# A two-layer graph attention network on one core: the finishing stage of the first layer, with the output bias, the two norms and the order of the work moved between engines

## The chip, the cores and the metric

The kernel runs on one core of a Trainium2 chip. The metric is device time in microseconds, from one launch of the program; lower is better. The core has five instruction streams that run side by side and meet only at semaphores: TensorE (PE in the profile, its weight loads as PEld), VectorE (DVE), ScalarE (ACT), GpSimd (POOL) and SyncE (SP, which issues all transfers here).

## The reference, cut to what matters

The input is x of shape (8, 2048, 256) in float32 and one adjacency matrix. The first layer is masked attention with 4 heads, whose result `ctx` is projected, added to x and normalised; the sum with x is normalised again. The second layer is a graph attention layer that reads this result.

```
out = ctx @ Wo.T + bo
out = out + x
out = (out - mean(out)) * rsqrt(var(out) + EPS) * gamma + beta
x = _layernorm(x + out)                  # x1, input of layer 1
q = (x @ W).reshape(B, N, H, D)          # layer 1 begins
e_src = einsum(q, a[:D]); e_dst = einsum(q, a[D:])
```

These lines, from `ctx @ Wo.T` to `e_dst`, are what the finishing stage computes.

## The kernel before, in words

The program (`program`, L1693) runs six stages one after the other: `prepare_weights`, `project_layer0`, `attend_layer0`, `finish_layer0`, `prepare_layer1`, `attend_layer1`. Each ends with a barrier of all engines. The change is in `finish_layer0` (L776 to L1104), with what it needs in `prepare_weights` and in the loads of `attend_layer1`.

`finish_layer0` goes over 16 halves: 8 batches, each cut into two halves of 1024 rows, held as 8 tiles of 128 rows by 256 columns (`TILES`), and in 4 chunks of two tiles (`CHUNKS`). For each half:

- SP loads the half of `ctx` (`load`, L837) and of `x` (L842), stores x1 (`store_x1`, L848) and stores the projected values with their column of ones (`store_v1`, L853) and the edge terms (L856). All its issues go through one queue in order, and each waits for its semaphore at the head of that queue.
- PE, in `front` (L941): per chunk four transposes of the context into PSUM (`turn`, L950) and four float32 products with `woT` (`project`, L960; a float32 product stands in the profile as two matmuls). In `back` (L970), once x1 of a half is there: 16 transposes of x1 (L978), then for each of 8 tiles two float32 products with the layer-1 weights `w1` (L985), 264 columns wide: 256 values and 8 edge columns. The order is `front(n+1)`, `back(n)`.
- ACT copies what PE leaves in PSUM: the turned context (L1010), the turned x1 (L1016), per tile the 8 edge columns (L1020) and the 256 values (L1021).
- POOL adds the bias to x for a whole half (`add_bo`, L899), adds beta to x for a whole half (`add_beta`, L909), and takes 1/sqrt(var + eps) for the 8 tiles after each of the two norms' statistics (`take_rstd`, L916 and L919).
- DVE does the rest (`residual`, `first_norm`, `second_norm`): adds the projection to x (L1058), takes statistics (L1043) and moments (L1047), subtracts the mean and multiplies by gamma (L1069, one instruction a tile), multiplies by 1/sqrt and adds x plus beta (L1077, one a tile), takes statistics and moments again, and normalises (L1090, one a tile). Its order is `residual(n)`, `first_norm(n)`, `second_norm(n)`, then the next half.

All engines but SP loop over pairs of halves with a hardware loop; buffers come in pairs, one for each half of a batch.

`prepare_weights` loads `W` into `w1` with one transfer (L142) and a row of `a` with the next (L143); DVE multiplies and reduces them into the 8 edge columns (L189, L196). `attend_layer1` loads 65 columns of values and ones a tile (L1325), which DVE multiplies by factors (L1503) and sums (L1521).

Of the kernel before, what the change touches and what calls it, by code (L numbers as in the profile page):

```python
# [17 lines left out]
P = 128  # L18
F = 256
# [3 lines left out]
DV = DH + 1  # L23
PAIRS = H // 2
# [41 lines left out]
class Scratch:  # L66


    def __init__(self, nc, B, N):
# [9 lines left out]
        self.v1 = nc.dram_tensor("v1_ones", [B, H, P, NT * DV], F32, kind="Internal")  # L79
# [5 lines left out]
class Constants:  # L85


    def __init__(self, nc, ctx, N):
# [4 lines left out]
        self.w1 = sb("w1", [P, FC, F + 2 * H], F32)  # L93
# [25 lines left out]
def prepare_weights(nc, c, w):  # L119

    with ExitStack() as ctx:
# [62 lines left out]
        def _(dve):  # L184
            dve.wait_ge(w1_loaded, 2 * DMA)
            heads = c.w1[:, :, 0:F].rearrange("p c (h d) -> p c h d", h=H)
            for s in range(2):
                for fc in range(FC):
                    last = nc.vector.tensor_tensor(  # L189
                        product[:, s, fc * H:(fc + 1) * H, :], heads[:, fc],  # L190
                        a_rows[:, s:s + 1, :].to_broadcast([P, H, DH]), ALU.mult)
            last.then_inc(product_ready, 1)
            dve.wait_ge(product_ready, 1)
            for s in range(2):
                for fc in range(FC):
                    nc.vector.tensor_reduce(c.w1[:, fc, F + s * H:F + (s + 1) * H],  # L196
# [579 lines left out]
def finish_layer0(nc, c, s, x, B, N):  # L776
# [3 lines left out]

    NT = N // P
    TILES = NT // 2
    CHUNKS = TILES // 2
    V1 = F + 2 * H
    with ExitStack() as ctx:
        sb, ps, sem = allocators(nc, ctx, "finish0")
        context = [sb(f"context_in{i}", [P, TILES, F], F32) for i in range(2)]
        x_in = [sb(f"x_in{i}", [P, TILES, F], F32) for i in range(2)]
        x_res = [sb(f"x_res{i}", [P, TILES, F], F32) for i in range(2)]
        x_out = [sb(f"x_out{i}", [P, TILES, F], F32) for i in range(2)]  # L790
        contextT = [sb(f"contextT{i}", [P, FC, 2, P], F32) for i in range(2)]
        outT = [sb(f"outT{i}", [P, CHUNKS, FC, 2, P], F32) for i in range(2)]
        v1 = [sb(f"v1_{i}", [P, H, TILES, DV], F32) for i in range(2)]
        edge = [sb(f"edge{i}", [P, TILES, 2 * H], F32) for i in range(2)]
        stats = sb("stats", [P, TILES, 6], F32)
        moments = sb("moments", [P, 2, TILES, 2], F32)
        var_eps = sb("var_eps", [P, 2, TILES], F32)
        rstd = sb("rstd", [P, 2, TILES], F32)
# [4 lines left out]
        loaded = [sem(f"loaded{i}") for i in range(2)]  # L803
# [3 lines left out]
        biased = sem("biased")  # L807
        added = sem("added")
        dve_step = sem("dve_step")
        stats_ready = sem("stats_ready")  # L810
        moments_ready = [sem(f"moments_ready{i}") for i in range(2)]
        shifted = sem("shifted")
        variance_ready = sem("variance_ready")
        held = sem("held")
        rstd_ready = [sem(f"rstd_ready{i}") for i in range(2)]
# [5 lines left out]
        ones_ready = sem("ones_ready")  # L821
        stored = [sem(f"stored{i}") for i in range(2)]
        x1_stored = [sem(f"x1_stored{i}") for i in range(2)]
        context_loaded = [sem(f"context_loaded{i}") for i in range(2)]
        sp_held = sem("sp_held")
        block = ctx.enter_context(nc.Block())
        STORES = 2

        @block.sync
        def _(sp):  # L830
            def load(b, i):

                rows = slice(i * TILES * P, (i + 1) * TILES * P)
                if not (isinstance(b, int) and b == 0):
                    hold(sp, turned, CHUNKS * (2 * b + i - 1), sp_held)
                at = s.ctx[bass.ds(b, 1), rows, :].rearrange("o (t p) f -> p (o t) f", p=P)
                sp.dma_start(context[i][:], at).then_inc(context_loaded[i], DMA)  # L837
                if not (isinstance(b, int) and b == 0):
                    hold(sp, biased, 2 * b + i - 1, sp_held)
                    hold(sp, shifted, 2 * b + i - 1, sp_held)  # L840
                at = x[bass.ds(b, 1), rows, :].rearrange("o (t p) f -> p (o t) f", p=P)
                sp.dma_start(x_in[i][:], at).then_inc(loaded[i], DMA)  # L842
# [886 lines left out]
```

## Time and profile before

| what | us |
|---|---|
| median of 3 runs | 4462.08 (4460.25 to 4472.93) |
| the profiled execution, its own time | 4468.19 |
| its span, first to last instruction | 4466.4 |
| first transfer of the finishing stage issued | at 2686.6 |
| last instruction on ACT of that stage | starts at 3170.5 |

The profile is one execution. A page of it gives busy time by engine; the timeline lists single instructions of an engine in order, joined where the same group repeats, with what ended an idle time in square brackets; the view by window gives busy time, granted TensorE clock (1.00 is 2.4 GHz, 0.50 is 1.2 GHz) and traffic for a stretch of time.

### The profile page before, as it was taken

To read this page: it belongs to the slowest core of one execution; us is meant where nothing else is said; L and a number is where in the kernel's file an instruction comes from. 1 tells how busy PE (TensorE), PEld (TensorE's weight loads), DVE (VectorE), ACT (ScalarE), POOL (GpSimd) and SP (SyncE) were. 2 spreads that over 40 slices of the span, in tenths; PEclk is the share of its full clock that TensorE was granted. 3 is DMA by queue.
4 is the path that set the end of the run, shared out by engine and by line. 5 is a ranking of instruction groups with operands and counts; after the bars stand their busy time and mean duration, and the time that the engine had idled before them with its cause. 6 is when DMAs were issued, how large, how long until landed. Compare 5 with 4: busy or idle time off the path is not lost. (4 is left out here: it accounts for less than half of the span.)

```text
span 4466.4 us, 151603 instructions
## 1 busy us (share of the span) xinstructions
PE 3774.9 (85%) x64084; PEld 3020.3 (68%) x64084; DVE 3939.4 (88%) x4546; ACT 2772.0 (62%) x3289; POOL 2350.4 (53%) x1014
## 2 busy tenths in 40 slices
PE   8889788888888888888888885776598889898986
PEld 4555566666666666666666664655498889898986
DVE  5666799999999999999999997999599889888986
ACT  3333466666666666666666661222398888898885
POOL 1111599999999999999999995444000000000000
PEclk9999899999999999999999997888799999999998
DMA  6776321221221212212212203444311221222121
GB/s 216 226 230 219 85 57 34 56 57 33 57 51 39 56 39 51 58 33 57 57 33 57 50 16 124 152 152 133 119 61 43 85 85 52 76 82 84 59 68 59
DMA packets 296749, 368.46 MB, mean 82 GB/s; under 512 B 89953, under 2 KB 257249, under 8 KB 290017
## 3 DMA queue, kind: packets, MB, share of 16 engines
q1 hardware_dynamic: 296160, 359.26, 26.9%
q8 instruction: 535, 8.77, 0.8%
q14 instruction: 54, 0.43, 0.0%
HBM read 222.37 MB, written 136.84 MB: 80 GB/s over the span
## 5 line engine op out<-in xcount | busy, mean ns | idle before, releaser
L645 ACT ACTIVATE attend_probs<-attend_probs,const_exp_bias 128x1024 f32<-128x1024 f32 x1024 | 1177.9, 1150 | 660.4 <-DVE attend_probs L678 656.5
L678 DVE SCALAR_TENSOR_TENSOR attend_probs<-attend_s_ps,layer_clip_mask 128x1024 f32<-128x1024 f32 x1024 | 1206.0, 1206 | 85.7 <-PE attend_s_ps L594 85.2
L1404 PE MATMUL attend_acc<-attend_high,attend_positive 128*128 128x65 bf16 x8192 | 1084.3, 197 | 111.2 <-DVE attend_negative L1489 80.7
L1404 PE MATMUL attend_acc<-attend_low,attend_positive 128*128 128x65 f16 x8192 | 1084.6, 196 | 19.6 <-issue 19.5
L1404 PE MATMUL attend_acc<-attend_high,attend_negative 128*128 128x65 bf16 x8192 | 1084.3, 196 | 9.2 <-issue 9.1
L1404 PE MATMUL attend_acc<-attend_low,attend_negative 128*128 128x65 f16 x8192 | 1083.9, 197 | 5.2 <-issue 5.2
L1436 ACT ACTIVATE attend_sign<-attend_src_row,attend_factors 128x2048 int8<-128x2048 f32 x512 | 987.6, 1989 | 120.4 <-DVE attend_positive L1484 104.4
L594 PE MATMUL attend_s_ps<-attend_q_high,attend_k_split 128*128 128x512 f16 x2048 | 799.6, 390 | 279.5 <-DVE attend_probs L678 213.4
L688 DVE TENSOR_TENSOR attend_rest<-attend_probs 128x1024 f16<-128x1024 f32 x512 | 965.2, 1885 | 0.0
L1404 PEld LDWEIGHTS attend_acc<-attend_high,attend_positive 128*128 128x128 fp8e4 x8192 | 823.6, 101 | 116.6 <-issue 114.5
L1404 PEld LDWEIGHTS attend_acc<-attend_low,attend_positive 128*128 128x128 fp8e4 x8192 | 813.1, 99 | 21.2 <-issue 21.1
L1404 PEld LDWEIGHTS attend_acc<-attend_high,attend_negative 128*128 128x128 fp8e4 x8192 | 814.3, 99 | 10.0 <-issue 9.9
L1404 PEld LDWEIGHTS attend_acc<-attend_low,attend_negative 128*128 128x128 fp8e4 x8192 | 816.7, 100 | 6.0 <-issue 6.0
L722 POOL TENSOR_TENSOR attend_rest<-attend_probs 128x1024 f16<-128x1024 f32 x320 | 725.6, 2279 | 151.6 <-ACT attend_probs L645 151.6
L594 PE MATMUL attend_s_ps<-attend_q_low,attend_k_split 128*128 128x512 f16 x2048 | 794.9, 388 | 0.0
L622 PE MATMUL attend_o_ps<-attend_values,attend_probs 128*128 128x64 f16 x6656 | 717.3, 197 | 0.0
L621 PE MATMUL attend_o_ps<-attend_values,attend_probs 128*128 128x65 f16 x6656 | 716.0, 195 | 1.3 <-DVE attend_rest L688 1.3
L624 PE MATMUL attend_o_ps<-attend_values,attend_rest 128*128 128x65 f16 x6656 | 713.5, 193 | 0.0
L621 PEld LDWEIGHTS attend_o_ps<-attend_values,attend_probs 128*128 128x128 bf16 x6656 | 632.2, 98 | 104.8 <-issue 9.4
L622 PEld LDWEIGHTS attend_o_ps<-attend_values,attend_probs 128*128 128x128 bf16 x6656 | 629.2, 99 | 103.2 <-issue 9.4
L745 POOL TENSOR_TENSOR attend_scaled<-attend_scaled 128x1024 f32<-128x1024 f32 (+1 forms) x256 | 662.3, 2587 | 15.1
L1374 POOL TENSOR_TENSOR attend_var_eps<-attend_moments,const_eps 128x8 f32<-128x8 f32 x16 | 8.0, 498 | 1232.3 <-DVE attend_moments L1595 1232.3
(120 smaller groups left out, 7103.3 us busy)
## 6 DMA issues: line engine op xcount, KB each, us to landing
attend_src_row<-src_rows SPq DMA_DIRECT2D x32, 1024.0 KB, 5.4
v_split<-project_v_out SPq DMA_DIRECT2D x32, 520.0 KB, 3.0
v_whole<-project_v_sum SPq DMA_DIRECT2D x32, 520.0 KB, 4.8
attend_values<-v_split SPq DMA_DIRECT2D x32, 520.0 KB, 6.9
attend_whole<-v_whole SPq DMA_DIRECT2D x32, 520.0 KB, 8.2
v_ones<-finish_v SPq DMA_DIRECT2D x16, 1040.0 KB, 7.4
attend_values<-v_ones SPq DMA_DIRECT2D x32, 520.0 KB, 3.3
project_x_in<-in_x SPq DMA_DIRECT2D x32, 512.0 KB, 5.8
```

Of the source, the lines that this page charges most:

```text
L594: mm = nc.tensor.matmul(s_ps[u % S_RING][:, kt, :], k_split[hh][:, key:key + P], q[hh][:, g * QG:(g + 1) * QG], start=half == 0, stop=half ...
L621: nc.tensor.matmul(to[:, 0:DV], w_high, v[:, 0, :], start=kt == 0, stop=False)
L622: nc.tensor.matmul(to[:, 0:DH], w_high, v[:, 1, 0:DH], start=False, stop=False, skip_group_check=True)
L624: mm = nc.tensor.matmul(to[:, 0:DV], w_rest, v[:, 0, :], start=False, stop=last)
L645: nc.scalar.activation(probs[u % P_RING][:], probs[u % P_RING][:], ACT.Exp, bias=c.exp_bias[:], scale=SCALE).then_inc(probs_ready, 1)
L678: nc.vector.scalar_tensor_tensor(out=probs[u % P_RING][:], in0=s_ps[u % S_RING][:], scalar=-RAW_CLIP, in1=c.clip_mask[:, KT * j:KT * (j + ...
L688: nc.vector.tensor_tensor(rest[u % P_RING][:], p[:], p[:].bitcast(BF16)[:, :, 1::2], ALU.subtract).then_inc(rest_dve, 1)
L722: nc.gpsimd.tensor_tensor(rest[u % P_RING][:], p[:], p[:].bitcast(BF16)[:, :, 1::2], ALU.subtract).then_inc(rest_pool, 1)
L745: nc.gpsimd.tensor_tensor(scaled[:, 0:width, :], scaled[:, 0:width, :], scaled[:, width:2 * width, :], ALU.add).then_inc(pool_step, 1)
L1374: nc.gpsimd.tensor_tensor(var_eps[k][:], moments[k][:, :, 1], c.eps[:, 0:TH], ALU.add).then_inc(variance_ready, 1)
L1404: mm = nc.tensor.matmul(to[:, side * DV:(side + 1) * DV], matrices[side][:, j2, cols], part[:, side, j, :], start=first, stop=False, skip_ ...
L1436: nc.scalar.activation(sign[u % S_RING][:, j2, :], src_row[h % 2][:], ACT.Sign, bias=factors[h][:, MINUS_DST, j:j + 1], scale=-1.0).then_i ...
```

## The change

The output bias is no longer added to x by POOL: DVE splits `bo` once into three bfloat16 parts in three rows of a tile (`split_bo`), and PE adds them to each projection with one bfloat16 product of a matrix of ones a tile. The two normalisations become ACT activations with a scale and a shift for each row, one a tile; POOL makes the shift (`-mean * rstd`) beside 1/sqrt. DVE is left with three instructions over a whole half (`shift_x`: x + beta; `gain`: times gamma; `add_x`: their sum) beside the residual additions and the statistics. The edge terms stand between the values of each head in `w1` (66 columns a head), so ACT copies a tile with one instruction and POOL picks the edge terms out for a half (`copy_edges`). The stored values are 67 columns a head and tile; layer 1 loads all 67 and uses the last 65. x has three buffers instead of two, `outT` one instead of two. The hardware loops of the stage are written out, and `back` runs two halves behind (`front(n+1)`, `back(n-2)`).

```diff
 # prepare_weights: W in two transfers, into 66 columns a head
-            sp.dma_start(c.w1[:, :, 0:F], w["W"].rearrange("(c p) f -> p c f", p=P)).then_inc(w1_loaded, DMA)
+            for fc in range(FC):
+                sp.dma_start(c.w1[:, fc, :, 2:VW], w["W"][fc * P:(fc + 1) * P, :].rearrange("p (h d) -> p h d", h=H)
+                             ).then_inc(w1_loaded, DMA)
...
 # finish_layer0, SP
+            def load(n):
+                if n >= 2:
+                    sp.wait_ge(turned, CHUNKS * (n - 1))
+                sp.dma_start(context[n % 2][:], rows(s.ctx, n)).then_inc(context_loaded[n % 2], DMA)
+                if n >= 3:
+                    sp.wait_ge(mid_ready, n - 2)
+                sp.dma_start(x_in[n % 3][:], rows(x, n)).then_inc(x_loaded[n % 3], DMA)
...
+            for n in range(2):
+                load(n)
+            for n in range(HALVES):
+                if n + 2 < HALVES:
+                    load(n + 2)
+                if n >= 2:
+                    store_x1(n - 2)
+                if n >= 3:
+                    store_v1(n - 3)
...
 # POOL
+            def take_rstd(n, norm):
+                i = n % 2
+                pool.wait_ge(moments_ready[norm], n + 1)
+                if n >= 1:
+                    pool.wait_ge(shift_ready[norm], n)
+                nc.gpsimd.tensor_tensor(minus_mean[norm][:], moments[norm][i][:, :, 0], minus_one[:], ALU.mult)
+                nc.gpsimd.tensor_tensor(var_eps[norm][:], moments[norm][i][:, :, 1], c.eps[:, 0:TILES], ALU.add
                                         ).then_inc(variance_ready, 1)
...
+                nc.gpsimd.tensor_tensor(rstd[norm][i][:], var_eps[norm][:], c.minus_half[:, 0:TILES], ALU.pow
+                                        ).then_inc(rstd_ready, 1)
+                pool.wait_ge(rstd_ready, count[0] + 1)
+                nc.gpsimd.tensor_tensor(shift[norm][i][:], minus_mean[norm][:], rstd[norm][i][:], ALU.mult
+                                        ).then_inc(shift_ready[norm], 1)
...
+            for n in range(HALVES + 1):
+                if n < HALVES:
+                    take_rstd(n, 0)
+                if n >= 3:
+                    copy_edges(n - 3)
+                if n >= 1:
+                    take_rstd(n - 1, 1)
...
 # PE
                 def project(k):
+                    if n >= 1:
+                        pe.wait_ge(added, CHUNKS * (n - 1) + k + 1)
                     for t in range(2):
+                        nc.tensor.matmul(o_ps[k][:, t, :], ones[:], bo_rows[:], start=True, stop=False)
+                        if t == 0:
+                            pe.wait_ge(turned_copied, CHUNKS * n + k + 1)
                         for fc in range(FC):
                             mm = nc.tensor.matmul(o_ps[k][:, t, :], contextT[k % 2][:, fc, t, :],
+                                                  c.woT[:, fc, :], start=False, stop=fc == FC - 1)
...
+            front(0)
+            for n in range(HALVES + 2):
+                if n + 1 < HALVES:
+                    front(n + 1)
+                if n >= 2:
+                    back(n - 2)
...
 # ACT
+            def first_norm(n, t):
+                i = n % 2
+                if t == 0:
+                    act.wait_ge(shift_ready[0], n + 1)
+                nc.scalar.activation(x_res[i][:, t, :], x_res[i][:, t, :], ACT.Identity,
+                                     bias=shift[0][i][:, t:t + 1], scale=rstd[0][i][:, t:t + 1]).then_inc(normed, 1)
...
+            for n in range(HALVES + 2):
                 for k in range(CHUNKS):
+                    if n + 1 < HALVES:
+                        copy_context(n + 1, k)
+                    if 2 <= n:
+                        for t in range(2):
+                            second_norm(n - 2, 2 * k + t)
                 for k in range(CHUNKS):
+                    if n >= 2:
+                        copy_out(n - 2, k)
                 for t in range(TILES):
+                    if n >= 2:
+                        copy_v1(n - 2, t)
+                    if n < HALVES:
+                        first_norm(n, t)
...
 # DVE
+            def shift_x(n):
+                dve.wait_ge(added, CHUNKS * (n + 1))
+                nc.vector.tensor_tensor(x_in[n % 3][:], x_in[n % 3][:],
+                                        c.beta[:].unsqueeze(1).to_broadcast([P, TILES, F]), ALU.add
+                                        ).then_inc(shifted, 1)
+
+            def gain(n):
+                i = n % 2
+                dve.wait_ge(normed, TILES * (n + 1))
+                nc.vector.tensor_tensor(x_res[i][:], x_res[i][:],
+                                        c.gamma[:].unsqueeze(1).to_broadcast([P, TILES, F]), ALU.mult
+                                        ).then_inc(scaled, 1)
...
+                nc.vector.tensor_tensor(x_mid[i][:], x_res[i][:], x_in[n % 3][:], ALU.add).then_inc(mid_ready, 1)
...
+            split_bo()
+            for n in range(HALVES + 1):
+                if n < HALVES:
+                    residual(n)
+                    aggregate(n, 0)
+                    shift_x(n)
+                if n >= 1:
+                    gain(n - 1)
+                    add_x(n - 1)
+                    measure_mid(n - 1)
+                    aggregate(n - 1, 1)
...
 # attend_layer1
-        values = [sb(f"values{i}", [P, NT, DV], F32) for i in range(2)]
+        rows = [sb(f"value_rows{i}", [P, NT, VW + 1], F32) for i in range(2)]
+        values = [t[:, :, 2:VW + 1] for t in rows]
```

The residual of a half is as before (four additions of 128x512 from PSUM and 8 statistics), but reads x itself. `second_norm` is like `first_norm`, from `x_mid` to `x_out`, with `shift_ready[1]`. `copy_context`, `copy_out` and `copy_v1` are the copies of L1010, L1016 and L1021, the last 264 columns wide.

## Rows read from the trace of the kernel before

**Rows 1.** Busy time by stretch; columns: PE, PEld, DVE, ACT, POOL, granted clock, DMA, GB/s.
```profile
2746.90:3137.80 390.90, 267.94 (x1279) 226.49 (x1277) 354.98 (x809) 106.88 (x314) 167.32 (x80) 0.85 0.42 136
```

**Rows 2.** Timeline of DVE, one half in the middle of the stage.
```profile
2819.61 2.47 DVE L1058 TENSOR_TENSOR finish_x_res<-finish_proj_ps,finish_x_res 128x512 f32<-128x512 f32 x4
2822.12 2.71 DVE L1043 BATCH_NORM_STATS2 finish_stats<-finish_x_res 128x6 f32<-128x256 f32 x8
2824.99 0.64 DVE L1047 BATCH_NORM_AGGREGATE finish_moments<-finish_stats 128x2 f32<-128x6 f32 x8 [0.16 <-DVE finish_stats L1043]
2825.70 7.57 DVE L1069 SCALAR_TENSOR_TENSOR finish_x_res<-finish_x_res,finish_moments,const_gamma 128x256 f32<-128x256 f32 x8
...
2842.22 6.76 DVE L1090 TENSOR_SCALAR finish_x_out<-finish_x_out,finish_moments,finish_rstd 128x256 f32<-128x256 f32 x8 [2.12 <-POOL finish_rstd L919]
2848.90 0.68 DVE L1058 TENSOR_TENSOR finish_x_res<-finish_proj_ps,finish_x_res 128x512 f32<-128x512 f32 x1
```

**Rows 3.** Timeline of DVE, the last half.
```profile
3143.92 3.30 DVE L1069 SCALAR_TENSOR_TENSOR finish_x_res<-finish_x_res,finish_moments,const_gamma 128x256 f32<-128x256 f32 x8
...
3156.16 2.67 DVE L1090 TENSOR_SCALAR finish_x_out<-finish_x_out,finish_moments,finish_rstd 128x256 f32<-128x256 f32 x8 [2.10 <-POOL finish_rstd L919]
```

**Rows 4.** Timeline of POOL, the same half in the middle.
```profile
2825.71 0.20 POOL L916 TENSOR_TENSOR finish_var_eps<-finish_moments,const_eps 128x8 f32<-128x8 f32 x1 [8.43 <-DVE finish_moments L1047]
2825.99 1.71 POOL L919 TENSOR_TENSOR finish_rstd<-finish_var_eps,const_minus_half 128x8 f32<-128x8 f32 x1
2827.67 4.53 POOL L909 TENSOR_TENSOR finish_x_out<-finish_x_in,const_beta 128x2048 f32<-128x2048 f32 x1
```

**Rows 5.** Timeline of PE, the same half: back, then front of a later one.
```profile
2819.75 3.76 PE L978 MATMUL finish_turn_ps<-const_ident,finish_x_out 128*128 128x128 f32 x16 [8.63 <-DVE finish_x_out L1090]
...
2831.65 1.04 PE L950 MATMUL finish_turn_ps<-const_ident,finish_context_in 128*128 128x128 f32 x8
2833.08 1.99 PE L960 MATMUL finish_proj_ps<-const_woT,finish_contextT 128*128 128x256 f32 x8 [0.39 <-ACT finish_contextT L1010]
...
2837.51 3.62 PE L960 MATMUL finish_proj_ps<-const_woT,finish_contextT 128*128 128x256 f32 x16
```

**Rows 6.** Busy time by stretch around that half, columns as in rows 1.
```profile
2819.70:2823.30 3.60, 3.55 (x16) 3.19 (x17) 3.57 (x8) 1.76 (x3) 0.00 (x0) 0.50 0.69 230
2823.30:2831.60 8.30, 8.30 (x33) 6.86 (x33) 8.07 (x19) 3.69 (x15) 5.81 (x3) 0.85 1.03 328
2831.60:2841.20 9.60, 9.13 (x49) 7.57 (x47) 8.27 (x27) 2.69 (x6) 1.54 (x3) 1.00 0.23 72
...
2852.60:2860.00 7.40, 7.40 (x34) 6.21 (x34) 7.21 (x19) 3.69 (x15) 4.92 (x3) 0.97 1.03 325
```

**Rows 7.** Timeline of PE in layer 0's attention: 512-column products at full clock.
```profile
2630.38 0.38 PE L594 MATMUL attend_s_ps<-attend_q_low,attend_k_split 128*128 128x512 f16 x1
2630.60 0.38 PE L594 MATMUL attend_s_ps<-attend_q_high,attend_k_split 128*128 128x512 f16 x1
```

**Rows 8.** Groups by line, layer 1: DVE over a half; then ACT's norms (timeline).
```profile
L1573 DVE SCALAR_TENSOR_TENSOR attend_work<-attend_work,attend_x 128x2048 f32<-128x2048 f32 x16 | 36.6, 2285 | 2.0 <-ACT attend_work L1442 2.0
...
4457.54 4.04 ACT L1447 ACTIVATE attend_work<-attend_x,attend_shift,attend_rstd 128x256 f32<-128x256 f32 x8 [6.35 <-DVE attend_shift L1601]
```

**Rows 9.** Groups by line, ACT's copies in the finishing stage: busy, mean ns, idle before.
```profile
L1021 ACT COPY finish_v<-finish_v_ps 128x256 f32<-128x256 f32 x128 | 48.7, 381 | 0.0
L1016 ACT COPY finish_outT<-finish_turn_ps 128x512 f32<-128x512 f32 x64 | 37.4, 586 | 220.6 <-PE finish_turn_ps L978 220.5
```

**Rows 10.** Timelines of PE and DVE at the stage's start, and of ACT at its end.
```profile
2692.22 1.97 PE L950 MATMUL finish_turn_ps<-const_ident,finish_context_in 128*128 128x128 f32 x8 [17.46 <-DMA finish_context_in<-context]
...
2703.09 0.69 DVE L1058 TENSOR_TENSOR finish_x_res<-finish_proj_ps,finish_x_res 128x512 f32<-128x512 f32 x1 [1.03 <-PE finish_proj_ps L960]
...
3170.47 0.38 ACT L1021 COPY finish_v<-finish_v_ps 128x256 f32<-128x256 f32 x1
```

**Rows 11.** Timeline of SP's queue in the weights stage: the load of W.
```profile
2.77 0.47 SPq L142 DMA_DIRECT2D const_w<-in_L_gnn_W  x1
```

More of the change, by code:

```diff
@@ L829, in _ @@
         @block.sync
         def _(sp):
[L831 to L842, printed above, removed]
@@ new lines, in _ @@
+            for n in range(2):
[7 more added lines that the diff above has]
+                    store_v1(n - 3)
+            for n in range(HALVES - 2, HALVES):
+                store_x1(n)
+            for n in range(HALVES - 3, HALVES):
+                store_v1(n)
+            for i in range(2):
+                sp.wait_ge(x1_stored[i], B * DMA)
+                sp.wait_ge(v1_stored[i], B * DMA)
+                sp.wait_ge(edge_stored[i], B * DMA)
@@ L886, in _ @@
         @block.gpsimd
         def _(pool):
[L888 removed]
+            nc.gpsimd.memset(ones[:], 1.0)
+            nc.gpsimd.memset(minus_one[:], -1.0)
             for i in range(2):
[L890 to L901 removed]
@@ L922, in half @@
[L922 to L937 removed]
+                last = nc.gpsimd.memset(v1[i][:, :, :, VW:VW + 1], 1.0)
@@ L939, in _, with front @@
+            for n in range(HALVES - 2, HALVES):
+                copy_edges(n)
         @block.tensor
         def _(pe):
-            def front(b, i):
-                half = 2 * b + i
-                pe.wait_ge(context_loaded[i], DMA * (b + 1))
+            def front(n):
+                i = n % 2
+                pe.wait_ge(context_loaded[i], DMA * (n // 2 + 1))
                 def turn(k):
-                    if k >= 2:
-                        pe.wait_ge(turned_copied, CHUNKS * half + k - 1)
+                    count = CHUNKS * n + k
+                    if count >= 2:
+                        pe.wait_ge(turned_copied, count - 1)
+                    if k < 2 and n >= 4:
+                        pe.wait_ge(out_copied, CHUNKS * (n - 3) - 1 + k)
@@ new lines, in second_norm @@
+            def second_norm(n, t):
+                i = n % 2
+                if t == 0:
+                    act.wait_ge(shift_ready[1], n + 1)
+                    if n >= 2:
+                        act.wait_ge(x1_stored[i], DMA * (n // 2))
+                        act.wait_ge(out_turned, CHUNKS * (n - 1))
+                last = nc.scalar.activation(x_out[i][:, t, :], x_mid[i][:, t, :], ACT.Identity,
+                                            bias=shift[1][i][:, t:t + 1], scale=rstd[1][i][:, t:t + 1])
+                if t == TILES - 1:
+                    last.then_inc(out_ready, 1)
@@ L1037, in _ @@
         @block.vector
         def _(dve):
-            def take_moments(half, norm, source):
-                if norm == 0 and not (isinstance(half, int) and half == 0):
-                    dve.wait_ge(moments_ready[1], half)
-                for t in range(TILES):
-                    last = nc.vector.bn_stats(stats[:, t, :], source[:, t, :])
-                last.then_inc(stats_ready, 1)
-                hold(dve, stats_ready, 2 * half + 1 + norm, held)
-                for t in range(TILES):
-                    last = nc.vector.bn_aggr(moments[:, norm, t, :], stats[:, t, :])
-                last.then_inc(moments_ready[norm], 1)
@@ L1084, in second_norm @@
-            def second_norm(b, i):
-                half = 2 * b + i
-                G = x_out[i]
-                dve.wait_ge(moments_ready[1], half + 1)
-                dve.wait_ge(rstd_ready[1], half + 1)
-                for t in range(TILES):
-                    last = nc.vector.tensor_scalar(G[:, t, :], G[:, t, :], moments[:, 1, t, 0:1],
-                                                   rstd[:, 1, t:t + 1], ALU.subtract, ALU.mult)
-                last.then_inc(out_ready, 1)
-            residual(0, 0)
```

367 lines of the change are left out of this document (169 added, 198 removed).

## The prediction, made before the changed kernel was run

> **What bounds the kernel now.** The page gives busy shares over all six stages and says nothing of one, so I read the finishing stage by itself. In its middle DVE is busy 355 of 391 us and PE 268, at a granted clock of 0.85 [rows 1]. DVE's timeline shows the period: the additions of one half start at 2819.61 and of the next at 2848.90, 29.3 us, with one hole of 2.12 us in which DVE waits for POOL's reciprocal root [rows 2]. PE's timeline shows the other side: before it can turn x1 it has waited 8.6 us for DVE's last instruction [rows 5], and ACT does little. So DVE sets this stage, 16 halves at 29.3 us.
>
> DVE is not slow by its own work alone. Eight L1069 take 7.57 us and eight L1090 take 6.76 us in the middle [rows 2], but 3.30 and 2.67 us in the last half [rows 3], where POOL has no large addition left. The difference, 4.3 and 4.1 us, is one POOL addition of 128x2048, 4.53 us, which begins among the L1069 and takes its normal time while DVE stands [rows 4]. The same happens with the bias at L1090. Without POOL's two additions the period would be 29.3 - 8.4 = 20.9 us.
>
> **The change on each engine, for one half.** I go engine by engine, because the stage becomes the slowest of them or the chain between them.
>
> DVE: four additions 2.47, twice statistics 2 x 2.71, twice moments with the short wait ahead of them 2 x 0.80 [rows 2]; L1069, L1077 and L1090 go. The three new instructions over 128x2048 with two SBUF inputs are not in this stage; layer 1 has that shape at 2.29 us [rows 8], and 8 tiles of L1069 at 3.30 are the far end [rows 3]. I take 2.29, the same shape. Sum 2.47 + 5.42 + 1.60 + 6.87 = 16.4 us.
>
> ACT: 16 norms of 128x256. Layer 1 does eight in 4.04 us, 0.5 each, the last 0.1 of each under the next [rows 8]; so 8.1. Eight copies of 128x512 at 0.59 are 4.7; eight of 264 columns at about 0.38 are 3.0 [rows 9]. Sum 15.8 us at most.
>
> POOL: two chains of four tiny instructions, three at 0.20 and one at 1.71 [rows 4], 2.4 us each, and one copy of the edge terms, 128x64 (between 0.2 and 4.53/32 + 0.2; nothing waits for it but a store). Both large additions leave.
>
> PE, front: now from 2831.65 to 2837.51 + 3.62 = 2841.13, 9.5 us, of which 0.39 is a wait for ACT's first copy [rows 5]. Added are 8 bias products of 256 columns in bfloat16. Products of 512 columns in 16 bits start 0.22 us apart at full clock [rows 7], so 0.11 each, 0.9 us; the upper end is 0.22 each, if the float32 weight load behind each is not hidden. ACT now ends the last half with a norm ahead of that first copy, which adds some 0.15 to the wait. Front: 10.5 us. PE, back: the products with w1 take 7.4 us at a clock of 0.97; the 16 transposes before them take 3.6 us at 0.50, straight after the idle time [rows 6]. Without idle time they run at the front's rate, 0.11 us each, 1.8, and about 0.4 for the hand-over of two buffers with ACT: 2.2. Back: 9.6 us. PE: 20.1 us.
>
> DMA: about 4.3 MB a half; 328 GB/s were moved in a full stretch [rows 6], so 13 us. It stays hidden, though the third load of x waits in SP's queue for `mid_ready`, ahead of the store of x1: in my table below that wait ends 5 us into a PE round, before x1 is ready at 8.
>
> So **PE becomes the bound**, at 20.1 us, if nothing late stands in front of it. I checked the late ones in a table of one round of `front(n+1)`, `back(n-2)`, with time 0 at its start. ACT copies at 0.9 and then goes copy, two norms, copy: 1.6 us a chunk against PE's 2.4, so x1 of n-2 is complete at 8.0, before PE turns it at 10.5. In the back ACT needs 0.38 + 0.5 us for each tile, a copy and a norm, against PE's 0.92. DVE starts `gain(n-1)` at 0, when ACT has finished its norms, and has the moments at 8.0; POOL's shift is there at 10.5, and ACT asks for it in the next round, 10 us later. DVE's additions for n+1 end at 10.5, its moments at 14; ACT asks 20 us later. DVE then idles some 4 us. Nothing but PE sets the round.
>
> What held DVE up can turn round: POOL's small instructions now meet three DVE instructions of 2.29 us with two inputs in SBUF, as L1069 has. Two bounds: L916 takes its 0.20 us beside L1069 [rows 4], so POOL may lose nothing; or each of a chain's four instructions waits for one DVE instruction to end, as DVE waited for POOL's, 9 us. In the steady round even that is inside the slack of 10. In the filling, where chains are on the path, I take 2 us, near the row, and keep 2 to 6 for the range. The Trainium skill has a rule that speaks for the upper bound, and so against the change (SBUF — State Buffer, "Who interferes with whom"): a VectorE instruction with two SBUF inputs and a GpSimd instruction that reads SBUF lock each other out for a whole instruction, whichever comes first. By that rule the sum would be some 4 us longer. The trace agrees where POOL came first (4.3 us lost by L1069), and shows no case where DVE did for this long.
>
> **The sum.** Filling: PE starts at 2692.2 as before, the first half's additions end at 2704 [rows 10]. From there by the table: moments of half 0 at 2706, shift at 2709 to 2711, norms by 2715; DVE is busy with half 1 until 2718, then `gain(0)`, `add_x(0)`, statistics, moments until 2726, shift 2729; DVE's additions for half 2 at 2726 release `front(3)`, which ends at 2737; `back(0)` ends at 2747. Then 12 rounds with both front and back: 12 x 20.1 = 241, to 2988. Then three rounds of back alone: ACT's 8 norms, 4.0 and 0.9 of waiting, with PE idle, then back at a partly lowered clock, 3.6 + 7.4: 16 us each, 48. End at 3036. Before, ACT's last copy starts at 3170.47 and ends at 3170.85 [rows 10]: 135 us less. Against it: POOL's copy of the last edge terms before their store, 0.5, and one more load of W in the weights stage, whose issue takes 0.47 [rows 11] (0 if the weights' transposes cover it). The bias split, 8 small DVE instructions, lies under the first load, which PE awaits for 17 us [rows 10]. Layer 1's wider rows, 67 against 65 columns, are loaded under the other heads, and the edge order is unchanged there: nothing. Net gain 134. The profiled execution took 4468.2, so 4334; the median of the runs is 6.1 lower than that execution, so **4328**.
>
> **Rivals.**
> - *Hand-overs between PE and ACT cost more.* If each copy and norm behind a wait takes its full 0.38 + 0.59 and a wake-up of 0.1, a tile costs 1.07 against 0.92, and each of four front steps some 0.5 more: 3 us a round, 36 in all, 4364. For it: both are in one ordered queue. Against: two buffers on both sides. 0.15.
> - *The lowered clock stays.* PE would still have short waits in each round. In the row after the idle time, PE was busy all of 8.3 us and was granted 0.85 [rows 6]; if the whole round had that, 20.1 x 1.00/0.85 = 23.6, 12 rounds, 4370. For it: that row. Against: the front, with the same 0.4 us waits, had 1.00. The Trainium skill (TensorE: Matmul & The Clock Gate, "A second HAM failure mode: psum-queue depth-cycling") tells of such swings from short idle times between groups of matmuls. 0.10.
> - *The filling is longer*, by the lock or late loads, with rounds as forecast: 5 to 12 us, 4338. 0.08.
> - *Slower: an ordered wait closes the ring.* `second_norm(n-2)` stands between ACT's copies for `front(n+1)`. If its shift came late, ACT would hold those copies, PE the projections, and DVE the next additions. Then a round is the chain: norms 4, DVE 8, POOL 2.4 and up to 9 of lock, the copies and norms 8, back 9.6: 32 to 41. Taking 33, it costs (33 - 29.3) x 15 = 55 more than before: 4517. It decides once the shift is over 10 us later than in my table, and is slower than before once over 19. Against: the lock gives 9 at most. 0.04.
> - *The stage gains nothing*, some wait I miss giving rounds near 29: 4455. 0.03.
>
> **How the numbers follow.** The runs before lie within 0.3% (13 us), which is about what a measurement can tell from no change. The forecast has 0.60, the first three rivals 0.33, all faster: 0.93; the same 0.03; slower 0.04. The low end takes PE's bare work, 19.2 a round, and a filling 10 us shorter: 4305. The high end, 4375, takes in the hand-overs and the clock. About 0.85 lies between.
>
> **What the profile would show.** Right: DVE's three groups of 128x2048 at 2.3 us and no group of 4 us on POOL; DVE idle some 4 us a half; PE's idle time in the stage gone but for the last three backs; a granted clock near 1.00; 20 us between one half's additions and the next; the stage's end near 3036. Wrong, if PE waits for ACT's copies by more than 1 us in a round, if its clock stays under 0.9, or if ACT waits on a shift in the middle of the stage.

## The result: 4353 us, and the profile after

| | before | after |
|---|---|---|
| median of 4 runs, us | 4466.57 (4460.25 to 4472.93) | 4353.22 (4348.83 to 4355.53) |
| profiled execution, us | 4468.2 | 4348.83 |
| finishing stage: PE's first instruction to the end of ACT's last copy | 478.6 | 344.8 |
| from there to layer 1's first matmul | 50.7 | 49.0 |
| layer 1, first to last matmul of its loop | 1210.4 | 1229.0 |

The ratio is 0.9745, 95% interval 0.9726 to 0.9764. The stage gives 133.8 us, as forecast (135). What lies behind it takes 16.8 more, which was not forecast: layer 1, whose computation the change leaves alone, takes 18.6 more, and the way to its first matmul 1.7 less.

The stage of the changed kernel by windows (columns as in [rows 1]): the filling, some twelve rounds, the last backs without a front.

```profile
2689.85:2746.90 57.05, 51.83 (x265) 42.42 (x266) 45.82 (x120) 27.46 (x54) 25.28 (x21) 0.89 0.58 186
2746.90:2987.00 240.10, 229.19 (x1256) 190.69 (x1255) 192.41 (x470) 187.54 (x395) 84.87 (x113) 1.00 0.59 204
2987.00:3034.65 47.65, 34.12 (x144) 27.99 (x144) 14.31 (x36) 30.25 (x65) 4.98 (x10) 0.82 0.39 138
```

PE is busy 229 of 240 us in the rounds, at full clock. It was busy 268 of 391 at 0.85 [rows 1]. DVE has gone from 355 of 391 to 192 of 240. One round of PE, by its timeline:

```profile
2846.76 1.04 PE L954 MATMUL finish_turn_ps<-const_ident,finish_context_in 128*128 128x128 f32 x8
2847.63 0.27 PE L962 MATMUL finish_proj_ps<-finish_bo_rows,finish_ones 128*128 128x256 bf16 x1
2848.36 1.13 PE L966 MATMUL finish_proj_ps<-const_woT,finish_contextT 128*128 128x256 f32 x4 [0.46 <-ACT finish_contextT L1016]
...
2857.03 1.04 PE L987 MATMUL finish_turn_ps<-const_ident,finish_x_out 128*128 128x128 f32 x8
2858.30 1.15 PE L987 MATMUL finish_turn_ps<-const_ident,finish_x_out 128*128 128x128 f32 x8 [0.24 <-ACT finish_outT L1041]
2859.29 7.29 PE L995 MATMUL finish_v_ps<-const_w,finish_outT 128*128 128x264 f32 x32
2866.41 0.27 PE L954 MATMUL finish_turn_ps<-const_ident,finish_context_in 128*128 128x128 f32 x1
```

From 2846.76 to 2866.41 are 19.65 us, with two waits of 0.46 and 0.24. The 8.6 us wait of [rows 5] is gone. DVE in the same round:

```profile
2841.83 2.26 DVE L1129 TENSOR_TENSOR finish_x_in<-finish_x_in,const_beta 128x2048 f32<-128x2048 f32 x1
2847.87 2.29 DVE L1136 TENSOR_TENSOR finish_x_res<-finish_x_res,const_gamma 128x2048 f32<-128x2048 f32 x1 [3.78 <-ACT finish_x_res L1022]
2850.19 2.29 DVE L1146 TENSOR_TENSOR finish_x_mid<-finish_x_res,finish_x_in 128x2048 f32<-128x2048 f32 x1
```

The large instructions take 2.26 to 2.29, as the row of the same shape said [rows 8], and DVE waits 3.78 a round. In the tail, PE waits 4.91, 4.91 and 4.41 for ACT's norms; the last back has two waits more (timelines of PE, ACT and SP):

```profile
2989.40 3.43 PE L987 MATMUL finish_turn_ps<-const_ident,finish_x_out 128*128 128x128 f32 x16 [4.91 <-ACT finish_x_out L1032]
...
3028.65 5.58 PE L995 MATMUL finish_v_ps<-const_w,finish_outT 128*128 128x264 f32 x24 [1.40 <-ACT finish_v L1049]
```
```profile
3028.13 0.67 ACT L1049 COPY finish_v<-finish_v_ps 128x264 f32<-128x264 f32 x2 [3.13 <-DMA v_ones<-finish_v]
```
```profile
3004.83 16.12 SPq L863 DMA_DIRECT2D x_layer<-finish_x_out  x2
3020.99 0.58 SPq L869 DMA_DIRECT2D v_ones<-finish_v  x1
```

SP issues the stores of x1 of halves 14 and 15 ahead of v1 of half 13, and the second waits until 3020.9; ACT needs that buffer again at 3025.

**Where the 17 us went.** The view of PE's waits in layer 1's loop, first of before, then of after (us in total, times, longest):

```profile
PE attend_acc L1404 <- DVE attend_negative L1489: 80.7, 15, 28.9
PE attend_acc L1404 <- issue: 43.5, 33, 3.2
PE attend_acc L1404 <- DVE attend_sums L1549: 20.3, 7, 3.6
```
```profile
PE attend_acc L1468 <- issue: 94.6, 65, 5.2
PE attend_acc L1468 <- DVE attend_negative L1553: 47.4, 13, 27.6
PE attend_acc L1468 <- DVE attend_sums L1613: 21.8, 7, 3.5
```

PE stands still for 51 us more with no releaser that the profile shows ("issue"), and 32 us less in waits for DVE. Where it happens (timelines of DVE and PE: the jump back to a new batch with the DVE instruction that it needs, and late in that batch), in the kernel before and then in the changed one:

```profile
3514.12 1.22 DVE L1489 TENSOR_TENSOR attend_negative<-attend_positive,const_edge_bytes 128x1024 int32<-128x1024 int32 x1
3516.00 0.22 PE L1404 MATMUL attend_acc<-attend_high,attend_positive 128*128 128x65 bf16 x1 [3.83 <-DVE attend_negative L1489]
...
3651.96 0.23 PE L1404 MATMUL attend_acc<-attend_low,attend_positive 128*128 128x65 f16 x1 [2.67 <-issue]
```
```profile
3533.92 1.22 DVE L1553 TENSOR_TENSOR attend_negative<-attend_positive,const_edge_bytes 128x1024 int32<-128x1024 int32 x1
3536.85 0.21 PE L1468 MATMUL attend_acc<-attend_high,attend_positive 128*128 128x65 bf16 x1 [4.87 <-issue]
3539.50 0.21 PE L1468 MATMUL attend_acc<-attend_low,attend_negative 128*128 128x65 f16 x1 [0.79 <-issue]
...
3656.23 0.19 PE L1468 MATMUL attend_acc<-attend_low,attend_positive 128*128 128x65 f16 x1 [2.65 <-issue]
```

A part of the 51 is a change of name. At a jump PE needs DVE's first matrix of the new batch, and in both kernels DVE ends it 3.17 us after PE's last matmul of the old one. Elsewhere in the loop PE starts 0.14 us behind such an end. At the seven jumps it starts 0.33 to 0.80 us behind it in the kernel before, and the view puts these waits under DVE; in the changed kernel it starts 0.83 to 2.06 us behind it, and the view puts six of the seven, 30.0 us, under "issue".

By place in a pass of the loop, whatever the view calls them, PE's waits after the first matmul of layer 1 add up to 115.7 us before and 136.2 after: at the jumps 26.1 and 34.0, in the first thousand matmuls 1.8 and 8.8, from there to matmul 3100 52.1 and 53.5, behind that 35.7 and 40.0. So most of what layer 1 lost lies at the jumps and just behind them. The stalls late in a batch are the larger sum, but the kernel before had nearly all of them.

Around the last line of the changed kernel, by windows and in SP's timeline:

```profile
3640.00:3645.00 5.00, 5.00 (x172) 5.00 (x169) 4.90 (x9) 5.00 (x5) 0.00 (x0) 1.00 0.01 3
3646.30:3653.40 7.10, 7.10 (x233) 7.01 (x230) 6.82 (x17) 7.10 (x7) 0.00 (x0) 1.00 0.90 276
3653.40:3656.30 2.90, 0.25 (x10) 0.16 (x6) 2.90 (x5) 2.90 (x3) 0.00 (x0) 1.00 0.17 53
```
```profile
3646.24 0.41 SPq L1409 DMA_DIRECT2D out<-attend_work  x1
3646.99 0.72 SPq L1405 DMA_DIRECT2D attend_x<-x_layer  x1
```

and the packets of the instruction queue (q8) in the trace's list of transfers:

```
3638.56 q8 16384 bytes took 0.96
3642.24 q8 16384 bytes took 0.94
3646.12 q8 16384 bytes took 0.93
3653.70 q8 16384 bytes took 1.12
```

PE's instructions come in packets of 16,384 bytes, some 3.7 us apart while it runs. (From 3065 to 4340 the queue carries 285; eight passes of 4,224 matmuls, at 127 a packet, are 266, an estimate from these counts.) A store and a load of 1 MB fill the DMA engines from 3646.3 (share 0.90). The next packet, due near 3650, starts at 3653.70; PE has stopped at 3653.6 and goes on at 3656.23. The stalls within a pass of the loop lie at borders about 127 matmuls, with as many weight loads, apart. Counted from the jump back, the first border is at matmul 82 in the kernel before and at 30 in the changed one. The Trainium skill (Runtime: NRT & Kernel Launch, "Instruction fetch mechanics") says the same of the blocks of 16 KiB and that a jump to a block not held stalls the engine; the trace agrees in so far as PE starts up to 2.06 us behind the matrix that it needs at a jump. The Trainium skill calls the cost of a border mostly hidden; here 64.6 us of waits in layer 1 (the 94.6 less the 30.0 at the jumps) are not.

### The profile page after: what moved, and what is told of

Its sections match the earlier page's. It is cut to its first block and busy times, and to the rows that moved or that the text cites. A ratio compares the mean times of both kernels' runs of the same rounds, so it can differ in the third digit from the quotient of the medians.

```text
span 4347.0 us, 151027 instructions
## 1 busy us (share of the span) xinstructions
PE 3767.1 (87%) x64212; PEld 3006.6 (69%) x64212; DVE 3749.3 (86%) x4218; ACT 2896.0 (67%) x3417; POOL 2239.6 (52%) x1064
## 5 line engine op out<-in xcount | busy, mean ns | idle before, releaser
L690 DVE TENSOR_TENSOR attend_rest<-attend_probs 128x1024 f16<-128x1024 f32 x512 | 932.8, 1822 | 0.0
L724 POOL TENSOR_TENSOR attend_rest<-attend_probs 128x1024 f16<-128x1024 f32 x320 | 711.6, 2235 | 137.2 <-ACT attend_probs L647 137.2
```

The source lines that it names most:

```text
L690: nc.vector.tensor_tensor(rest[u % P_RING][:], p[:], p[:].bitcast(BF16)[:, :, 1::2], ALU.subtract).then_inc(rest_dve, 1)
L724: nc.gpsimd.tensor_tensor(rest[u % P_RING][:], p[:], p[:].bitcast(BF16)[:, :, 1::2], ALU.subtract).then_inc(rest_pool, 1)
```

## The experiments

Theory A: the change made PE's code ahead of layer 1 longer, so the loop lies otherwise against the packets, and they collide otherwise with the jump and the loads. Rival B: the value rows of 67 columns.

**1. Moving the borders (a_pad75, a_pad40, b_pad52).** In the changed kernel, 75 or 40; in the kernel before, 52:

```diff
+            for _ in range(75):
+                nc.tensor.matmul(acc[PSUM_BANKS - 1][:, 0, 0, 0:1], c.ident16[:], c.ident16[:, 0:1], start=True, stop=True)
             with pe.Fori(0, B) as b:
```

> The changed kernel with 75 one-column matmuls (150 TensorE instructions) into an unused accumulator just ahead of layer 1's loop; nothing else is changed, and they take some 5 to 10 us once. Theory A (layer 1 lost 17 us because TensorE's instructions moved against the borders at which it waits for nothing but its own instructions, which stood at matmul 82 of a loop pass before and at 30 after, 127 apart): the borders go back to 82, layer 1 returns to 1210 to 1214 us, the time falls by about 12 to 17 us, to 4335. Rival B (the rows of 67 columns, loads or reads, cost it): layer 1 stays at 1229 and the time rises by the 5 to 10 us of the pads, about 4356.

Measured: 4322.52, ratio 0.9686 (0.9665 to 0.9706); layer 1 at 1206.4. Layer 1 gains 22.6 us, more than expected, and the time 31: the profiled execution also began the finishing stage 4.5 us earlier, ahead of anything that the pads touch.

> The kernel before with 52 such matmuls ahead of layer 1's loop, which moves its borders from matmul 82 of a pass to 30, where the changed kernel has them. Theory A: layer 1 gets some 17 us longer, 1227 to 1230 us, and the time rises to about 4483. Rival B: layer 1 stays at 1210, time 4466 plus the 4 to 7 us of the pads.

Measured: 4483.07, ratio 1.0041 (1.0024 to 1.0058); layer 1 at 1229.2. PE's waits in layer 1, a_pad75 and then b_pad52 (the 38.1 hold no jump, the 94.7 all seven, 32.4 us):

```profile
PE attend_acc L1468 <- issue: 38.1, 25, 3.3
```
```profile
PE attend_acc L1404 <- issue: 94.7, 59, 5.1
```

> The changed kernel with 40 such matmuls: the borders move to matmul 117 of a pass, so that the first border after the jump back lies furthest from it. Theory A: layer 1 at most as long as with 75, 1205 to 1214 us, time near 4335. Rival B: layer 1 at 1229, time 4350 to 4355.

Measured: 4346.03, ratio 0.9727 (0.9706 to 0.9748); layer 1 at 1229.9, PE's issue waits 68.6. Wrong: PE is idle at the jump for no longer than before (3.6 to 4.2 us, 27.2 in all), but other borders fall beside loads (matmuls 1504, 2513, 3270, 3777); the 68.6 hold no jump.

So the position alone makes the kernel before 17 us slower and the changed one 31 us faster by their medians, with nothing but 52 and 75 one-column matmuls added; A holds. The finer idea, that the distance of the first border from the jump alone decides, fell with the 40. Why a border at 30 makes the jump itself longer than one at 82 is not shown.

**2. The wider rows alone (b_rows67).**

```diff
-        v1 = [sb(f"v1_{i}", [P, H, TILES, DV], F32) for i in range(2)]
+        v1 = [sb(f"v1_{i}", [P, H, TILES, VW + 1], F32) for i in range(2)]
...
-        values = [sb(f"values{i}", [P, NT, DV], F32) for i in range(2)]
+        rows = [sb(f"value_rows{i}", [P, NT, VW + 1], F32) for i in range(2)]
+        values = [t[:, :, 2:VW + 1] for t in rows]
```

> The kernel before with layer 1's value rows widened from 65 to 67 columns, as the change has them: stored, loaded and read with that stride, the two columns in front holding zeros. The finishing stage is otherwise as before. Theory A: no change beyond 2 us, 4466. Rival B: layer 1 gets some 17 us longer, time near 4483.

Measured: 4468.92, ratio 1.0002 (0.9988 to 1.0015); layer 1 at 1210.9. Rival B is out.

**3. Without the loads (a_noloads).**

```diff
-                sp.dma_start(src_row[i][:], at).then_inc(src_loaded[i], DMA)
+                if counted and head < 2:
+                    sp.dma_start(src_row[i][:], at).then_inc(src_loaded[i], DMA)
+                else:
+                    sp.sem_inc(src_loaded[i], DMA)
```

and the same for x1 after the first batch.

> The changed kernel, where layer 1 loads its source rows for the first two heads only and x1 for the first batch only (later ones compute with stale data). Theory (TensorE's instruction packets come late where these 1 MB loads fill the 16 DMA engines, and it stands still): the stalls around matmuls 1544, 3308, 3816 and 3943 of a pass, 49 us in the profiled execution, go, all but those beside the stores of the output and those that a wait for DVE takes up: layer 1 at 1185 to 1210, time 4310 to 4330. The stall at the jump back, with no transfer beside it, stays at 4 to 5 us. Rival (the stalls come from the borders alone, whatever the traffic): layer 1 stays at 1225 to 1230, time 4350.

Measured: 4293.91, ratio 0.9617 (0.9601 to 0.9633); layer 1 at 1176.2. The jump of the batch shown above, in this kernel:

```profile
3518.33 0.21 PE L1474 MATMUL attend_acc<-attend_high,attend_positive 128*128 128x65 bf16 x1 [4.79 <-issue]
3520.87 0.22 PE L1474 MATMUL attend_acc<-attend_low,attend_negative 128*128 128x65 f16 x1 [0.68 <-issue]
```

PE's issue waits fall from 94.6 to 42.4 and layer 1 by 53 us, more than expected. The wait at the jump stays, 33.2 us in all for 34.0, the first 3.17 of each for DVE as before. Behind matmul 3100 PE's waits fall from 40.0 to 5.9, though the stores of the output are still there; in the batch before the jump shown, the packets around these stores come 3.5 to 4.6 us apart. So the packets late in a batch are late because of the loads. This is a cost that the kernel before has too, not the cause of most of the 18.6 us.

**4. POOL's two additions alone (b_nopool).**

```diff
-                nc.gpsimd.tensor_tensor(x_res[i][:], x_in[i][:],
-                                        c.bo[:].unsqueeze(1).to_broadcast([P, TILES, F]), ALU.add
-                                        ).then_inc(biased, 1)
+                pool.sem_inc(biased, 1)
```

> The kernel before without POOL's two additions of 128x2048 a half: the output bias and beta are left out, DVE takes x itself as its second input at L1058 and L1077, POOL only passes the semaphores on, and the load of x waits for L1077 too. Theory of the prediction (POOL's two additions cost DVE 8.4 us of each 29.3): additions 20.9 us apart, range 20 to 22.5, the stage some 126 us shorter, 4340. Rival (DVE's long groups have another cause, or PE is no faster than 29): the period stays over 27, time over 4430.

Measured: 4333.12, ratio 0.9708 (0.9688 to 0.9728). DVE's timeline:

```profile
2834.70 2.49 DVE L1055 TENSOR_TENSOR finish_x_res<-finish_proj_ps,finish_x_in 128x512 f32<-128x512 f32 x4
...
2840.77 3.30 DVE L1066 SCALAR_TENSOR_TENSOR finish_x_res<-finish_x_res,finish_moments,const_gamma 128x256 f32<-128x256 f32 x8
...
2853.01 2.67 DVE L1087 TENSOR_SCALAR finish_x_out<-finish_x_out,finish_moments,finish_rstd 128x256 f32<-128x256 f32 x8 [2.10 <-POOL finish_rstd L916]
2855.59 2.49 DVE L1055 TENSOR_TENSOR finish_x_res<-finish_proj_ps,finish_x_in 128x512 f32<-128x512 f32 x4
```

The period is 20.89, where 20.9 was worked out, and the stage takes 356.0, 122.6 less (126). 7.57 became 3.30 and 6.76 became 2.67 [rows 2]. So most of what the change gains is time that DVE lost to two additions of another engine; but this kernel leaves them out, and a whole one must make them somewhere.

**5. One half less in flight (a_two).**

```diff
-                if n >= 2:
-                    back(n - 2)
+                if n >= 1:
+                    back(n - 1)
```

with the same shift of the norms and copies on ACT, and of two waits of PE.

> The changed kernel with back(n-1) and its norms in the round of front(n+1), one half later less than back(n-2): two halves in flight, nothing else moved. Theory (the third half is what lets PE set the round): the round becomes the chain front 10.5, back 9.6 with the first norms between its copies, gain, addition, statistics and moments 8 to 8.5, POOL's shift 2.4, 31 us in all; the stage is some 140 us longer, about 4490. Rival (two are enough, PE's 20 us set the round as before): rounds of 19.7 to 21, 4340 to 4370.

Measured: 4523.18, ratio 1.0127 (1.0110 to 1.0144), slower than the kernel before. PE's and DVE's timelines:

```profile
2853.06 2.08 PE L966 MATMUL finish_proj_ps<-const_woT,finish_contextT 128*128 128x256 f32 x4 [8.97 <-ACT finish_contextT L1016]
```
```profile
2840.94 2.29 DVE L1136 TENSOR_TENSOR finish_x_res<-finish_x_res,const_gamma 128x2048 f32<-128x2048 f32 x1 [5.43 <-ACT finish_x_res L1022]
...
2871.65 2.29 DVE L1136 TENSOR_TENSOR finish_x_res<-finish_x_res,const_gamma 128x2048 f32<-128x2048 f32 x1 [5.43 <-ACT finish_x_res L1022]
```

The round is 30.71 for 31 expected. ACT holds the copies for the front behind second_norm, whose shift it awaits for 10.06 us a round, PE waits 8.97, the additions come late: the closed ring of the prediction's slower rival, built on purpose. The stage takes 512.6, 168 more; I had counted the 11 us for 13 rounds, and they fall on 15.

**6. PE without the bias products (a_nobias).**

```diff
-                        nc.tensor.matmul(o_ps[k][:, t, :], ones[:], bo_rows[:], start=True, stop=False)
```

> The changed kernel without the 8 products of a half that add the output bias (the bias is left out); 128 one-column matmuls ahead of layer 1 keep the number of TensorE instructions before its loop. Theory (PE sets the round): a round of 18.8 instead of 19.65, the stage's end some 11 us earlier, 4342, with layer 1 at 1229 as in the changed kernel. Rival (ACT or the chain sets it, PE's products lie under other waits): the round stays at 19.65, PE waits 0.9 longer, time 4350.

Measured: 4356.54, ratio 0.9761 (0.9744 to 0.9777). PE's timeline:

```profile
2837.13 1.04 PE L954 MATMUL finish_turn_ps<-const_ident,finish_context_in 128*128 128x128 f32 x8
2838.83 1.97 PE L965 MATMUL finish_proj_ps<-const_woT,finish_contextT 128*128 128x256 f32 x8 [0.66 <-ACT finish_contextT L1015]
...
2856.07 1.04 PE L954 MATMUL finish_turn_ps<-const_ident,finish_context_in 128*128 128x128 f32 x8
```

The round is 18.94 and the stage 336.3, 8.5 shorter: PE sets the round (the wait for ACT's first copy takes 0.2 of the 0.9). The total shows none of it, because layer 1 took 1248.0: the borders, which were to stay at 30, stood at 1. The number of PE's instructions had not stayed the same, though that of its matmuls had; waits that had been on the products are the likely reason, which was not looked into.

**7. Beta's addition back on POOL (a_poolbeta).**

```diff
-                nc.vector.tensor_tensor(x_in[n % 3][:], x_in[n % 3][:],
+                nc.gpsimd.tensor_tensor(x_in[n % 3][:], x_in[n % 3][:],
```

moved behind POOL's second chain of a half.

> The changed kernel with the addition of beta (L1129, 128x2048) back on POOL, behind its second chain of a half; TensorE's instructions are unchanged. Theory (with three halves in flight POOL's 4.5 us lie beside DVE's residual additions and in its 3.8 us of idle time, PE still sets the round): round 19.6 to 19.9, time 4345 to 4360. Rival (POOL's addition again stops DVE for its whole length, 4.3 us or more a round, and holds up POOL's own chain): a round of 22 or more, over 4380.

Measured: 4356.38, ratio 0.9757 (0.9734 to 0.9779), no change from the changed kernel; the stage takes 343.3. POOL's timeline in the changed kernel, then in this one:

```profile
2841.99 2.16 POOL L907 TENSOR_TENSOR finish_minus_mean<-finish_moments,finish_minus_one 128x8 f32<-128x8 f32 x1 [3.30 <-DVE finish_moments L1124]
2844.11 0.20 POOL L908 TENSOR_TENSOR finish_var_eps<-finish_moments,const_eps 128x8 f32<-128x8 f32 x1
```
```profile
2857.13 4.56 POOL L930 TENSOR_TENSOR finish_x_in<-finish_x_in,const_beta 128x2048 f32<-128x2048 f32 x1
2861.63 0.22 POOL L907 TENSOR_TENSOR finish_minus_mean<-finish_moments,finish_minus_one 128x8 f32<-128x8 f32 x1
```

PE's rounds stay at 19.65. POOL's 4.56 us stand beside L1108, whose first input is in PSUM, and the statistics, and these keep their times (0.67, 0.74). And L907, which took 2.16 beside L1129, takes 0.22 once L1129 is gone.

**8. Versions that beat both (a_tail75, a_x1late, a_best75).**

```diff
             for n in range(HALVES - 2, HALVES):
                 store_x1(n)
-            for n in range(HALVES - 3, HALVES):
-                store_v1(n)
+                store_v1(n - 1)
+            store_v1(HALVES - 1)
...
                         for k in range(2):
                             store_out(b - 1, k)
-                            load_x1(b, k)
+                            if last:
+                                load_x1(b, k)
```

with load_x1(b - 1, k) behind the factors of heads 2 and 3.

> The changed kernel with 75 one-column matmuls ahead of layer 1's loop, and SP's last stores in the order in which they come ready (x1 of half 14, v1 of 13, x1 of 15, v1 of 14 and 15). Theory (ACT's last 3.1 us wait is for the store of v1 of half 13, queued behind a wait for x1 of half 15): that wait goes, PE's wait of 1.4 us behind it too, 1 to 3 us less than with the 75 alone: 4319 to 4322. Rival (the store itself is late): no change, 4322.5.

Measured: 4327.32 (4318.92 to 4336.12), ratio 0.9685 (0.9665 to 0.9704): nothing that the runs could tell from a_pad75. In the profile ACT's 3.13 us wait is gone and the stage takes 342.3 for 344.3, but layer 1 varies by more than that.

> The changed kernel, where layer 1's two loads of x1 for a batch move from just behind the stores of the output, in the last head, to the next batch's second and third heads, behind their factors; they are needed only at that batch's end. TensorE's instructions are unchanged. Theory (a store and a load of 1 MB together hold TensorE's instruction packets up, one alone hardly does): the stalls near matmuls 3308 and 3816 of a pass, 36 us in all, fall to 5 to 15, layer 1 to 1200 to 1215, time 4322 to 4337. Rival (the source rows alone do it): layer 1 at 1225 or more, 4350.

Measured: 4334.15, ratio 0.9707 (0.9689 to 0.9726); layer 1 at 1217.8, a little over the range. The stalls near 3308 and 3816 fall from 36 to 10 us, but 34 us stand at matmuls 1043, 1417 and 4070, where 1 us stood before, the first and the last of them right behind the loads in their new place. That a load alone hardly does it was wrong.

> Both edits of layer 1 and the order of the stores: 75 one-column matmuls ahead of the loop, x1 loaded in the next batch, the last stores of the finishing stage in order. If the two gains in layer 1 add up, 1185 to 1195 us there and 4295 to 4308; if the 75 already moved the packets out of the way of those transfers, 1203 to 1207 and 4318 to 4322.

Measured: 4303.75, ratio 0.9650 (0.9625 to 0.9674); layer 1 at 1186.0. Layer 1 gains 43.0 us, where the two edits alone gained 22.6 and 11.2. So the gains do add up; the 9 us beyond their sum are not explained, and layer 1 of one and the same code differed by 6 us between a_pad75 and a_tail75.

Layer 1 in all kernels, by the first border's place (for 40 pads by count, otherwise as the stalls show it):

| first border | kernels and layer 1, us |
|---|---|
| about 80 | before 1210.4, b_rows67 1210.9, b_nopool 1205.6, a_pad75 1206.4, a_tail75 1212.1; x1 later: a_best75 1186.0 |
| about 30 | after 1229.0, b_pad52 1229.2, a_two 1235.5, a_poolbeta 1236.5; x1 later: a_x1late 1217.8; no loads: a_noloads 1176.2 |
| 117 | a_pad40 1229.9 |
| 1 | a_nobias 1248.0 |

## Why the prediction was right, and which step failed

The time lies in the range and the sign is right; the median is 25 us over the forecast.

- **PE becomes the bound**: right, 19.65 for 20.1. The front took 10.27 (10.5) and the back 9.38 (9.6). The product behind a bias product starts 0.10 to 0.11 after it, as taken from [rows 7]. Experiment 6 shows that PE's own work sets the round, experiment 5 that with two halves in flight it does not.
- **DVE's lost 8.4 us**: right, by experiment 4 to within 0.1. But the prediction read it as the price of POOL's additions as such. Experiment 7 shows that it is the price of where they stand: beside L1069 and L1090, not beside additions from PSUM.
- **ACT at most 15.8**: 187.5 us in 240.1, 15.3 a round. In the back it has no idle time, 0.89 a tile, and PE's 0.89 a tile is the same: there the two are level, where 0.88 against 0.92 was forecast.
- **The lock**: taken at 2 us for the filling. In the filling one chain on POOL took 8.4 us for 2.4, beside L1129, L1136 and L1146 (POOL's timeline):

```profile
2715.05 2.16 POOL L907 TENSOR_TENSOR finish_minus_mean<-finish_moments,finish_minus_one 128x8 f32<-128x8 f32 x1 [5.61 <-DVE finish_moments L1124]
2717.17 2.25 POOL L908 TENSOR_TENSOR finish_var_eps<-finish_moments,const_eps 128x8 f32<-128x8 f32 x1
2719.50 3.68 POOL L913 TENSOR_TENSOR finish_rstd<-finish_var_eps,const_minus_half 128x8 f32<-128x8 f32 x1
2723.26 0.20 POOL L916 TENSOR_TENSOR finish_shift<-finish_minus_mean,finish_rstd 128x8 f32<-128x8 f32 x1
```

  The filling ended at 2748.5 for 2747, having started 2.4 earlier, so 4 us late. The Trainium skill's rule (SBUF — State Buffer, "Who interferes with whom"), that an instruction with two SBUF inputs on DVE and a reader on POOL shut each other out whichever comes first, agrees: L907 at 2.16 shows the side that the trace before did not. It does not cover every case: in [rows 4] L916 begins 0.01 us after the first L1069 has begun, which has two SBUF inputs too, and takes 0.20; why is not shown. How much of the 4 us is the lock's was not tested by itself.
- **Rounds and tail**: 12 rounds took 235.8 for 241, the tail 50 for 48 (backs of 15.5 for 16, and the store in SP's queue, which was not seen). That the stage came within 1 us, 344.8 for 343.8, is luck: the filling is 4 us over, the rounds 5 under, the tail 2 over.
- **The clock** did not stay down: 1.00 in the rounds. **Hand-overs** cost 0.7 a round in all, not 3 more.
- **"Layer 1's wider rows ... nothing"**: right about the rows, and the step that failed all the same. It asked only what data the change moves into layer 1 and took its time as untouched. That time depends on where PE's loop lies against its instruction packets. The step put at nothing measures 18.6 us, most of it at the jump back and just behind it. What lies behind the stage takes 16.8 more, since the way to layer 1 is 1.7 shorter. With the stage's 1.0, less the 2.4 by which the stage began earlier and some 0.6 of small terms, this makes the 14.8 by which the profiled execution missed 4334; the other 10 are that this execution lies 4.4 under the median of its runs, where that of before lay 6.1 over.

## What to carry to other kernels

When a second engine has long elementwise work, ask beside which instructions it will stand before asking which engine should do it: the same addition cost 4 us or nothing. A ring of engines with ordered queues is priced by its depth: with one half less in flight the same instructions were slower than the kernel that they replace. And after any change to a long program, compare a stage that was not touched. Add PE's waits up by their place in the loop, not by the name that the view gives them: the same jump stands under DVE in one kernel and under "issue" in the other. If they grew, move the loop by a few dozen tiny instructions, by more than one distance (75 of them took 22.6 us off layer 1 here, 40 nothing), and keep large transfers apart, before judging the change by the total.

## What the hardware showed that was not expected

- Layer 1, with the same instructions in its loop, and the same loads, took 1206 to 1248 us depending on how many PE instructions stood ahead of it.
- A packet of 16,384 bytes of PE's instructions that is 4 us late behind 1 MB transfers stops PE for 2.65 us. At a jump back PE is idle for 3.5 to 4.0 us in the kernel before and 4.0 to 5.2 in the changed one. Of this 3.17 us are DVE's in both; PE starts 0.33 to 0.80 us behind DVE in the one and 0.83 to 2.06 in the other, which stands still up to 1 us more at the border soon after.
- A tiny POOL instruction of 0.20 us takes 2.16 when a DVE instruction of 128x2048 with both inputs in SBUF has begun 0.16 us before it.
